# The last attention's keys and values made in the routing stages, a second PT buffer, and identity products at stage starts

## The chip, the cores and the metric

The kernel runs on one core of one Trainium2 chip, as one launch. A core has five engines that run side by side and wait for each other by semaphores: TensorE (PE: matrix products and transposes), VectorE (DVE), ScalarE (ACT), GpSimd (POOL) and SyncE (SP, here only DMA issues). The metric is the device time of one launch in microseconds (us). In the trace the clock that is granted to TensorE has two levels, 1.2 and 2.4 GHz, shown as 0.5 and 1.0.

## The reference

Four layers over x (64 x 64 x 128, so 4096 tokens of 128 channels) and a context of the same shape. Each layer adds an attention-like block and then a feed-forward block to the residual; a layer norm stands before every block. Layers 0 and 3 have the same attention, with 16 heads of width 8:

```python
qh = _split(q @ Wq.T + bq, 16)        # q: the normed rows
kh = _split(k @ Wk.T + bk, 16)        # k, v: the context
vh = _split(v @ Wv.T + bv, 16)
score = jnp.einsum('bhqd,bhkd->bhqk', qh, kh) / jnp.sqrt(8)
out = jnp.einsum('bhqk,bhkd->bhqd', jax.nn.softmax(score, axis=-1), vh)
return merge(out) @ Wo.T + bo
```

Keys and values come from the context alone, which is an input and the same in all layers. Layer 1 has a single-head attention, layer 2 an mLSTM; layers 0 to 2 have a feed-forward block of routed experts (each token goes to its two best of 8, 16 and 8 experts, layer 2 with a fallback), layer 3 a ternary one.

## The kernel before

Tokens are handled as 32 tiles of 128 rows (two sequences each) and as 8 groups of 4 tiles. The stages follow each other, each with its own buffers: `mha` (layer 0, about 0 to 176 us), routing and experts, the single-head attention, routing and experts, the mLSTM (to 887), routing (892 to 942) and experts (to 1087), `mha` again (layer 3, 1089.6 to 1276.4), and `quantised_ffn` (1282.8 to the end).

`mha` is written by hand as one loop over n for each engine; an engine runs its instructions in the order of the text. For tile j: `scores` (L540) multiplies queries QT by Km, the keys laid out per head, into one of two banks p_s; VectorE takes the largest (L438) and subtracts it (L444) into D; TensorE turns D in two halves (`turn`, L569) into the single bank p_t, of which ScalarE takes the exponential into PT (L349); `weigh` (L556) multiplies PT by the values V2, which carry a column of ones for the sums; VectorE takes the reciprocal (L449) and makes O (L455); `turn_back` (L576) and `output` (L562) give the result, which ScalarE copies to ysb (L343) and GpSimd adds to the residual (L310). Iteration n on TensorE holds scores(n+1), weigh(n-1), output(n-3), turn(n,0), turn_back(n-2), turn(n,1). PT is one buffer: the first exponential of tile j waits until weigh(j-1) is through (`act.wait_ge(o_ps, j)`), and turn_back(j) waits until result j-1 has been copied out.

Once per group, in one of the four iterations each, stand the product of the keys (L584, `keys`), of the values (L591, `values`), the turning of the normed rows (L601, `turn_rows`) and the product of the queries (L606, `queries`). All use the bank p_j, so each waits until ScalarE has copied the one before. ScalarE copies keys to KT, and SyncE spreads KT over Km with 16 DMAs per group, issued one after the other (L269). ScalarE copies the values with four activations (L372) into V2, a ring of three groups.

In layer 3 the input is not there yet: the experts' results lie in memory, and GpSimd gathers two rows of them for each token with indirect DMAs (L170), two for each tile, 13 tiles ahead in a ring. VectorE adds them to the residual (L182). GpSimd also takes the roots for the norm (L299). The loop of layer 3 further makes the ternary weights of the last stage on VectorE (L2003 to L2009).

A routing stage makes logits (TensorE), picks the best two (VectorE), counts tokens per expert with two products (L838, L839; once, or nine times in layer 2), computes places on VectorE, and then runs the rows' loop: 64 products (L844) whose operands VectorE makes just ahead. In `run_experts` GpSimd gathers a tile of rows (L1076), TensorE turns it (x, L1144), and two rounds of products follow (h, L1138; y, L1150).

## Time and profile before

| | us |
|---|---|
| median of 3 runs | 1413.78 (1413.57 to 1414.62) |
| the profiled execution | 1418.58 |
| its span in the trace | 1416.5 |
| TensorE busy | 1140.7 (81%) |
| VectorE busy | 925.8 (65%) |
| ScalarE busy | 726.6 (51%) |
| GpSimd busy | 591.3 (42%) |
| mean granted clock | 0.888 |

All times of rows are from the profiled execution, counted from the start of its span. The 2.1 us between its own time and the span lie around the first and last recorded instruction. A row of the timeline merges neighbouring instructions of one kind; its second column runs from the first start to the last end, and with matrix products the ends overlap the next start, so spacing from start to start tells more than the busy time. "Idle before" says how long the engine had nothing, and who released it.

### The profile page before, as it was taken

The page shows a single profiled execution, that of the slowest core. Times are in us where ns is not written, and L with a number is a line of the kernel's source. Part 1 is how long each engine was busy: PE and PEld are TensorE (multiplying, and loading weights), DVE is VectorE, ACT ScalarE, POOL GpSimd, SP SyncE. Part 2 cuts the span into 40 slices and gives each one's busy share as a digit, 9 for nine tenths or more (in the row PEclk, how much of TensorE's full clock was granted, in tenths as well). Part 3 has the DMA queues.
Part 4 walks back from the last instruction along what each step waited for, and adds up shares of the span by engine and source line. Part 5 has one row for each costly group of instructions (what it writes and reads, how often), then busy time and mean ns, then how long its engine had stood idle before and what let it go on. Part 6 is the DMA issues. An engine that isn't in the chain of part 4 may idle for free. (4 is left out here: it accounts for less than half of the span.)

```text
span 1416.5 us, 33030 instructions
## 1 busy us (share of the span) xinstructions
PE 1140.7 (81%) x10552; PEld 871.4 (62%) x10553; DVE 925.8 (65%) x2868; ACT 726.6 (51%) x1440; POOL 591.3 (42%) x655
## 2 busy tenths in 40 slices
PE   6999868999279848999554797459997589985998
PEld 3666558999146738999422464349997356651333
DVE  5766585666368595666664399675665698845774
ACT  3656445666145335666334565526663356644675
POOL 4221135453574115545376099324543777310000
PEclk9999968999689958999777899659998699996999
DMA  4232012222244212223556142202223322100000
GB/s 119 56 89 68 5 60 56 68 70 65 69 149 157 99 53 60 70 69 68 107 119 130 35 128 79 60 19 70 69 70 89 102 53 61 31 8 2 18 20 23
DMA packets 107590, 97.14 MB, mean 69 GB/s; under 512 B 28497, under 2 KB 89298, under 8 KB 107282
## 3 DMA queue, kind: packets, MB, share of 16 engines
q1 hardware_dynamic: 88818, 56.58, 15.0%
q0 software_dynamic: 13472, 27.37, 8.4%
q10 hardware_dynamic: 5184, 11.72, 2.4%
q8 instruction: 64, 1.05, 0.3%
q14 instruction: 52, 0.43, 0.1%
HBM read 68.07 MB, written 23.86 MB: 65 GB/s over the span
## 5 line engine op out<-in xcount | busy, mean ns | idle before, releaser
L1076 POOL DMA_INDIRECT L_ffn_e_xin<-normed_rows,L_ffn_row_token x224 | 211.6, 945 | 273.7 <-PE L_ffn_e_p_x L1144 187.3
L1113 DVE TENSOR_TENSOR L_ffn_e_hT<-L_ffn_e_p_h,L_ffn_w_b 128x512 f32<-128x512 f32 x224 | 155.0, 692 | 144.3 <-PE L_ffn_e_p_h L1138 143.9
L1138 PE MATMUL L_ffn_e_p_h<-L_ffn_e_xT,L_ffn_e_w 128*128 128x128 f32 x1792 | 242.4, 279 | 0.2 <-issue 0.2
L1150 PE MATMUL L_ffn_e_p_y<-L_ffn_w_w,L_ffn_e_hT 128*128 x1792 | 236.1, 275 | 0.0
L1138 PEld LDWEIGHTS L_ffn_e_p_h<-L_ffn_e_xT,L_ffn_e_w 128*128 128x128 f32 x1792 | 224.0, 196 | 0.3 <-issue 0.3
L1100 ACT ACTIVATE L_ffn_e_hT<-L_ffn_e_hT 128x512 f32<-128x512 f32 x224 | 141.2, 630 | 161.6 <-DVE L_ffn_e_hT L1113 157.4
L1150 PEld LDWEIGHTS L_ffn_e_p_y<-L_ffn_w_w,L_ffn_e_hT 128*128 128x128 f32 x1792 | 217.5, 192 | 0.1
L1096 ACT ACTIVATE L_ffn_e_w<-L_ffn_w_w 128x512 f32 x224 | 137.4, 617 | 86.4 <-PEq L89 74.6
L170 POOL DMA_INDIRECT L_xattn_rows<-expert_rows,slot_back x128 | 128.3, 1002 | 58.2 <-issue 35.0
L438 DVE TENSOR_REDUCE L_xattn_mx<-L_xattn_p_s 128x16 f32<-128x1024 f32 x64 | 78.3, 1224 | 71.3 <-PE L_xattn_p_s L540 71.0
L310 POOL TENSOR_TENSOR residual<-residual,L_xattn_ysb 128x128 f32<-128x128 f32 x64 | 29.2, 457 | 172.0 <-ACT L_xattn_ysb L343 171.9
L556 PEld LDWEIGHTS L_xattn_p_o<-L_xattn_V,L_xattn_PT 128*64 128x64 f32 x2048 | 66.4, 140 | 53.2 <-issue 49.0
L349 ACT ACTIVATE L_xattn_PT<-L_xattn_p_t 128x512 f32<-128x512 f32 x128 | 76.3, 596 | 42.0 <-PE L_xattn_p_t L569 38.6
L2263 PE MATMUL L_ffn_m_p_h<-L_ffn_w1t,L_ffn_m_xT 128*64 128x512 f32 x384 | 91.5, 612 | 0.0
L569 PE MATMUL L_xattn_p_t<-identity,L_xattn_D 128*128 128x128 f32 x512 | 80.6, 282 | 9.1 <-DVE L_xattn_D L444 6.6
L1124 DVE TENSOR_TENSOR L_ffn_e_y<-L_ffn_e_p_y,L_ffn_w_b 128x128 f32<-128x128 f32 x224 | 64.9, 290 | 28.0 <-PE L_ffn_e_p_y L1150 14.7
L540 PE MATMUL L_xattn_p_s<-L_xattn_Km,L_xattn_QT 64*64 64x512 f32 x512 | 72.1, 636 | 8.4 <-DMA L_xattn_Km<-L_xattn_KT 5.1
L569 PEld LDWEIGHTS L_xattn_p_t<-identity,L_xattn_D 128*128 128x128 f32 x512 | 60.4, 145 | 28.3 <-DVE L_xattn_D L444 19.6
L1144 PE MATMUL L_ffn_e_p_x<-identity,L_ffn_e_xin 128*128 128x128 f32 x224 | 63.0, 281 | 16.5 <-DMA L_ffn_e_xin<-normed_rows,L_ffn_row_token 16.5
L1198 POOL DMA_INDIRECT L_xattn_rows<-expert_rows,L_xattn_where x64 | 61.1, 954 | 36.0 <-issue 18.3
L444 DVE TENSOR_TENSOR L_xattn_D<-L_xattn_p_s,L_xattn_mx 128x1024 f32<-128x1024 f32 x64 | 75.6, 1181 | 0.1
L556 PE MATMUL L_xattn_p_o<-L_xattn_V,L_xattn_PT 128*64 128x18 f32 x2048 | 73.3, 214 | 2.9 <-DVE L_xattn_O L455 2.5
(354 smaller groups left out, 2058.7 us busy)
## 6 DMA issues: line engine op xcount, KB each, us to landing
expert_rows<-L_ffn_e_y SPq DMA_DIRECT2D x224, 64.0 KB, 1.6
L_xattn_cT<-in_ctxT_dram SPq DMA_DIRECT2D x32, 256.0 KB, 3.2
L_ffn_w_w<-in_L_ffn_w_dram SPq DMA_DIRECT2D x14, 512.0 KB, 4.5
normed_rows<-L_ffn_r_xn SPq DMA_DIRECT2D x24, 256.0 KB, 2.3
L_ffn_w_w<-in_L_ffn_w_dram ACTq DMA_DIRECT2D x8, 768.0 KB, 5.1
L_xattn_c<-in_ctx_dram SPq DMA_DIRECT2D x16, 256.0 KB, 5.2
L_xattn_Km<-L_xattn_KT SPq DMA_DIRECT2D x251, 16.0 KB
L_ffn_e_xin<-normed_rows,L_ffn_row_token POOLq DMA_INDIRECT x224
```

What stands on the lines that cost most here:

```text
L170: self.nc.gpsimd.indirect_dma_start(out=self.rows[:, slot, k, :], out_offset=None, in_=self.kit.expert_out[0:self.rows_there, :], in_offse ...
L349: nc.scalar.activation(PT[:, h * 512:(h + 1) * 512], p_t[:, :], ACT.Exp, scale=SCALE).then_inc(pT_ready, 1)
L438: nc.vector.tensor_reduce(mx[:, j % 2, :], by_head(j), AX.X, ALU.max).then_inc(mx_ready, 1)
L556: ins = nc.tensor.matmul(p_o[b * S:(b + 1) * S, i * VW:(i + 1) * VW], PT[:, i * P + b * S:i * P + (b + 1) * S], V2[:, g % V_RING * NB + t ...
L569: ins = nc.tensor.transpose(p_t[:, i * P:(i + 1) * P], D[j % 2][:, (4 * h + i) * P:(4 * h + i + 1) * P], kit.ident[:, :])
L1076: nc.gpsimd.indirect_dma_start(out=xin[:, i % D, :], out_offset=None, in_=kit.normed[:, :], in_offset=bass.IndirectOffsetOnAxis(ap=r.row_t ...
L1096: nc.scalar.activation(w1[(s + 3) % D][:, :], kit.W1[:, bass.ds(expert[u], 1), :].squeeze(1), ACT.Copy).then_inc(w1_ready, 1)
L1100: nc.scalar.activation(hidden, hidden, ACT.Gelu).then_inc(g_ready, 1)
L1113: nc.vector.tensor_tensor(hT[s][:, :, :], p_h[s % 2][:, :].rearrange("p (k t) -> p k t", t=P), kit.B1[:, bass.ds(expert[u + 2], 1), :].squ ...
L1138: ins = nc.tensor.matmul(p_h[s % 2][:, k * P:(k + 1) * P], w1[s][:, k * P:(k + 1) * P], xT[:, s, :], start=True, stop=True)
L1150: ins = nc.tensor.matmul(p_y[s % 2][:, 0:C], hT[(s + 2) % D][:, k, :], kit.W2[:, bass.ds(expert[u], 1), k, :].squeeze(1), start=(k == 0), ...
L2263: ins = nc.tensor.matmul(p_h[s][i * S:(i + 1) * S, :], xT[j // GT % 2][:, b + i, k:k + S], q.w1t[:, k, :], start=False, stop=(k == TAPS - ...
```

## The change

It has four parts.

1. The loop of `mha`, both layers. PT gets a second buffer, so the first exponential of tile j waits for weigh(j-2). TensorE's iteration becomes scores(n+1), turn_back(n-2), output(n-3), turn(n,0), queries, weigh(n-1), keys, values, turn_rows, turn(n,1). turn_back(j) waits for OT of tile j-1 and for result j-2; output(j) for result j-1. ScalarE's `turned` moves ahead of the first exponential, VectorE's `subtract` directly behind `largest`.
2. The keys and values of layer 3. A new class `LastKeys` makes them in the routing stages (groups 0 and 1 in the first, 2 to 4 in the second, 5 to 7 in the third): context and weights are loaded as the stage begins, the products stand between the counts and the rows' loop, the copies behind ScalarE's last exponentials, memsets of two values' buffers (128 x 1152 each) on GpSimd ahead of its wait for the picks, and SyncE stores 256 KB of keys and 590 KB of values per group in memory. In layer 3 the 16 DMAs of Km read the stored keys, and one DMA per group loads the values; the weights Wk and Wv, the context, KT, two products, five copies and the memset of V2 are gone there. `turn_rows` waits for the queries before instead of the values.
3. Identity products: `keep_busy` multiplies the identity by itself, 128 x 128, and nobody reads the result. Both attentions: 4 before the first turn, 2 before the first queries, 2 in each of the two iterations behind the last turn, 5 at the end. Layer 0 only: 6 before the first keys, 4 before the first values, 5 before the first scores. Layer 3 only: 56 before the first turn_rows. Others: 9 as each experts' stage begins, 8 and 28 at the end of the single-head attention and the mLSTM, 20 as the ternary stage begins.
4. Layer 0 keeps its keys' and values' products in its loop.

```diff
@@ mha, ScalarE @@
-                if h == 0 and j >= 1:
-                    act.wait_ge(o_ps, j)
-                nc.scalar.activation(PT[:, h * 512:(h + 1) * 512], p_t[:, :], ACT.Exp, scale=SCALE).then_inc(pT_ready, 1)
+                if h == 0 and j >= 2:
+                    act.wait_ge(o_ps, j - 1)
+                nc.scalar.activation(PT[j % 2][:, h * 512:(h + 1) * 512], p_t[:, :], ACT.Exp, scale=SCALE).then_inc(pT_ready, 1)
...
                 if tile(n - 3):
                     copy_y(n - 3)
+                if tile(n - 2):
+                    turned(n - 2)
                 if tile(n):
                     exponential(n, 0)
@@ mha, SyncE @@
+            def values(g):
+                if g == 1:
+                    sp.wait_ge(xn_ready, 1)
+                if g >= V_RING:
+                    sp.wait_ge(o_ps, GT * (g - V_RING) + GT)
+                slots = V2[:, g % V_RING * NB:(g % V_RING + 1) * NB].rearrange("p b i c -> p (b i c)")
+                sp.dma_start(slots, kit.values_far[g]).then_inc(values_in[g % V_RING], 16)
@@ mha, VectorE @@
                 if tile(n + 1):
                     largest(n + 1)
+                if tile(n + 1):
+                    subtract(n + 1)
                 if tile(n - 1):
                     inverse_sums(n - 1)
...
-                if tile(n + 1):
-                    subtract(n + 1)
@@ mha, TensorE @@
             def output(j):
                 pe.wait_ge(oT_ready, j + 1)
+                if j >= 1:
+                    pe.wait_ge(y_out, j)
...
             def turn(j, h):
+                if j == 0 and h == 0:
+                    keep_busy(kit, p_o, 4)
...
                 if j >= 1:
-                    pe.wait_ge(y_out, j)
+                    pe.wait_ge(oT_ready, j)
+                if j >= 2:
+                    pe.wait_ge(y_out, j - 1)
...
-                if g >= 1:
+                if far and g >= 2:
+                    pe.wait_ge(qT_ready, g)
+                elif g >= 1 and not far:
                     pe.wait_ge(v_ready, g + 1)
+                if g == 0 and results:
+                    keep_busy(kit, p_s[1], 56)
                 pe.wait_ge(xn_ready, g + 1)
...
-                if tile(n - 1):
-                    weigh(n - 1)
+                if tile(n - 2):
+                    turn_back(n - 2)
                 if tile(n - 3):
                     output(n - 3)
+                if n > TILES:
+                    keep_busy(kit, p_t, 2)
                 if tile(n):
                     turn(n, 0)
                 for g in due(n, "asked"):
                     queries(g)
-                if tile(n - 2):
-                    turn_back(n - 2)
+                if tile(n - 1):
+                    weigh(n - 1)
@@ LastKeys, TensorE @@
+        nc.tensor.matmul(self.p_k[i % 2][:, :], self.Wk[:, :], self.cT[i][:, :], start=True, stop=True).then_inc(self.k_ps, 1)
+        if i >= 2:
+            pe.wait_ge(self.v_made, i - 1)
+        for t in range(GT):
+            ins = nc.tensor.matmul(self.p_v[i % 2][:, t * C:(t + 1) * C], self.cT[i][:, t * P:(t + 1) * P], self.Wv[:, :], start=True, stop=True)
+        ins.then_inc(self.v_ps, 1)
@@ run_experts, TensorE @@
             pe.wait_ge(*experts)
+            keep_busy(kit, p_idle, 9)
```

TensorE, layer 3, two iterations near the loop's end without projections. p_s: scores, p_t: the turned half, p_o: weigh, p_y: turn_back (from the identity) and output (from Wo). Before:

```order
L540 MATMUL L3_xattn_p_s1<-L3_xattn_Km1,L3_xattn_QT1 64x512 x4
L556 MATMUL L3_xattn_p_o<-L3_xattn_V2,L3_xattn_PT 64x18 x16
L562 MATMUL L3_xattn_p_y<-L3_xattn_Wo,L3_xattn_OT 128x128
L569 MATMUL L3_xattn_p_t<-identity,L3_xattn_D0 128x128 x4
L576 MATMUL L3_xattn_p_y<-identity,L3_xattn_O0 128x128
L569 MATMUL L3_xattn_p_t<-identity,L3_xattn_D0 128x128 x4
```

Now, in the same place:

```order
L576 MATMUL L3_xattn_p_s1<-L3_xattn_Km1,L3_xattn_QT1 64x512 x4
L620 MATMUL L3_xattn_p_y<-identity,L3_xattn_O0 128x128
L602 MATMUL L3_xattn_p_y<-L3_xattn_Wo,L3_xattn_OT 128x128
L611 MATMUL L3_xattn_p_t<-identity,L3_xattn_D0 128x128 x4
L594 MATMUL L3_xattn_p_o<-L3_xattn_V2,L3_xattn_PT1 64x18 x16
L611 MATMUL L3_xattn_p_t<-identity,L3_xattn_D0 128x128 x4
```

weigh has moved between the two turns, and turn_back ahead of output.

TensorE, layer 3, the end of the loop. Before:

```order
L556 MATMUL L3_xattn_p_o<-L3_xattn_V2,L3_xattn_PT 64x18 x16
L562 MATMUL L3_xattn_p_y<-L3_xattn_Wo,L3_xattn_OT 128x128
L576 MATMUL L3_xattn_p_y<-identity,L3_xattn_O0 128x128
L562 MATMUL L3_xattn_p_y<-L3_xattn_Wo,L3_xattn_OT 128x128
L576 MATMUL L3_xattn_p_y<-identity,L3_xattn_O1 128x128
L562 MATMUL L3_xattn_p_y<-L3_xattn_Wo,L3_xattn_OT 128x128
```

Now:

```order
L620 MATMUL L3_xattn_p_y<-identity,L3_xattn_O0 128x128
L602 MATMUL L3_xattn_p_y<-L3_xattn_Wo,L3_xattn_OT 128x128
L594 MATMUL L3_xattn_p_o<-L3_xattn_V2,L3_xattn_PT1 64x18 x16
L620 MATMUL L3_xattn_p_y<-identity,L3_xattn_O1 128x128
L602 MATMUL L3_xattn_p_y<-L3_xattn_Wo,L3_xattn_OT 128x128
L92 MATMUL L3_xattn_p_t<-identity 128x128 x2
L602 MATMUL L3_xattn_p_y<-L3_xattn_Wo,L3_xattn_OT 128x128
L92 MATMUL L3_xattn_p_t<-identity 128x128 x7
```

The turn_back of tile 30 stands ahead of the last weigh, and behind that weigh only one turn_back is left.

TensorE, first routing stage, from the counts to the first rows of the rows' loop (p_rows). Before, and then now:

```order
L838 MATMUL L0_ffn_r_p_tot<-L0_ffn_r_both,ones16 128x256
L839 MATMUL L0_ffn_r_p_not<-L0_ffn_r_both,not_earlier16 128x256
L844 MATMUL L0_ffn_r_p_rows<-L0_ffn_r_token_at0,L0_ffn_r_at_row0 128x72 x8
L844 MATMUL L0_ffn_r_p_rows<-L0_ffn_r_token_at1,L0_ffn_r_at_row1 128x72 x8
L844 MATMUL L0_ffn_r_p_rows<-L0_ffn_r_token_at0,L0_ffn_r_at_row0 128x72 x8
```

```order
L994 MATMUL L0_ffn_r_p_not<-L0_ffn_r_both,not_earlier16 128x256
L806 MATMUL L0_ffn_r_p_x0<-L0_ffn_r_cT0,L0_ffn_r_Wk 128x512
L810 MATMUL L0_ffn_r_p_l0<-L0_ffn_r_Wv,L0_ffn_r_cT0 128x128 x4
L806 MATMUL L0_ffn_r_p_x1<-L0_ffn_r_cT1,L0_ffn_r_Wk 128x512
L810 MATMUL L0_ffn_r_p_l1<-L0_ffn_r_Wv,L0_ffn_r_cT1 128x128 x4
L1003 MATMUL L0_ffn_r_p_rows<-L0_ffn_r_token_at0,L0_ffn_r_at_row0 128x72 x8
```

Two groups of keys' and values' products now stand between the counts and the loop; in the other two routing stages it is three.

## Rows read from the trace of the kernel before

**Rows 1.** Windows: length, busy (instructions) of PE, PEld, DVE, ACT, POOL; clock, DMA, GB/s

```profile
1090.00:1176.30 86.30, 62.29 (x595) 38.13 (x596) 68.71 (x149) 37.67 (x83) 66.74 (x72) 0.79 0.34 90
1176.30:1212.60 36.30, 35.64 (x440) 23.58 (x440) 32.20 (x75) 23.03 (x55) 24.36 (x29) 1.00 0.23 57
1212.60:1249.00 36.40, 35.68 (x444) 23.67 (x445) 26.51 (x52) 23.12 (x55) 7.19 (x12) 1.00 0.10 21
```

**Rows 2.** Timeline of PE, last attention, one iteration without projections

```profile
1257.60 1.09 PE L540 MATMUL L_xattn_p_s<-L_xattn_Km,L_xattn_QT 64*64 64x512 f32 x8
1258.62 1.11 PE L556 MATMUL L_xattn_p_o<-L_xattn_V,L_xattn_PT 128*64 128x18 f32 x32
...
1261.37 0.63 PE L569 MATMUL L_xattn_p_t<-identity,L_xattn_D 128*128 128x128 f32 x4 [0.46 <-DVE L_xattn_D L444]
1261.92 0.66 PE L540 MATMUL L_xattn_p_s<-L_xattn_Km,L_xattn_QT 64*64 64x512 f32 x4
```

**Rows 3.** Timeline of PE, first attention, an iteration with keys

```profile
111.67 1.09 PE L540 MATMUL L_xattn_p_s<-L_xattn_Km,L_xattn_QT 64*64 64x512 f32 x8 [0.28 <-issue]
...
114.81 1.08 PE L584 MATMUL L_xattn_p_j<-L_xattn_cT,L_xattn_Wk 128*128 128x512 f32 x2
115.73 0.60 PE L569 MATMUL L_xattn_p_t<-identity,L_xattn_D 128*128 128x128 f32 x4
116.27 1.09 PE L540 MATMUL L_xattn_p_s<-L_xattn_Km,L_xattn_QT 64*64 64x512 f32 x8
```

**Rows 4.** Timeline of DVE, last attention, its first tile and a later one

```profile
1117.01 1.23 DVE L438 TENSOR_REDUCE L_xattn_mx<-L_xattn_p_s 128x16 f32<-128x1024 f32 x1 [3.80 <-PE L_xattn_p_s L540]
1118.27 1.23 DVE L444 TENSOR_TENSOR L_xattn_D<-L_xattn_p_s,L_xattn_mx 128x1024 f32<-128x1024 f32 x1
...
1182.07 1.23 DVE L438 TENSOR_REDUCE L_xattn_mx<-L_xattn_p_s 128x16 f32<-128x1024 f32 x1 [0.38 <-PE L_xattn_p_s L540]
1183.21 0.25 DVE L449 RECIPROCAL L_xattn_rs<-L_xattn_p_o 128x16 f32<-128x16 f32 x1
```

**Rows 5.** Timeline of all engines, end of the last attention

```profile
1271.59 0.29 DVE L455 TENSOR_TENSOR L_xattn_O<-L_xattn_p_o,L_xattn_rs 128x128 f32<-128x128 f32 x1
...
1273.82 0.45 PE L576 MATMUL L_xattn_p_y<-identity,L_xattn_O 128*128 128x128 f32 x1 [0.46 <-ACT L_xattn_ysb L343]
...
1275.97 0.45 POOL L310 TENSOR_TENSOR residual<-residual,L_xattn_ysb 128x128 f32<-128x128 f32 x1 [1.70 <-ACT L_xattn_ysb L343]
```

**Rows 6.** Timeline of all engines, start of the last attention

```profile
1094.71 2.94 DVE L494 MEMSET L_xattn_V<- 128x3456 f32 x1 [0.67 <-issue]
...
1095.27 0.94 POOL L170 DMA_INDIRECT L_xattn_rows<-expert_rows,slot_back  x1 [0.30 <-issue]
...
1109.20 3.92 POOL L170 DMA_INDIRECT L_xattn_rows<-expert_rows,slot_back  x1 [0.30 <-issue]
...
1109.62 1.11 PE L601 MATMUL L_xattn_p_t<-identity,L_xattn_xn 128*128 128x128 f32 x4 [10.19 <-ACT L_xattn_xn L382]
...
1122.28 1.05 POOL L299 TENSOR_TENSOR L_xattn_rstd<-L_xattn_var,minus_half 128x4 f32<-128x4 f32 x1 [1.66 <-DVE L_xattn_var L475]
```

**Rows 7.** Timeline of PE, start of the first attention

```profile
19.71 2.53 PE L540 MATMUL L_xattn_p_s<-L_xattn_Km,L_xattn_QT 64*64 64x512 f32 x16 [2.67 <-DMA L_xattn_Km<-L_xattn_KT]
...
24.31 1.91 PE L591 MATMUL L_xattn_p_j<-L_xattn_Wv,L_xattn_cT 128*128 128x128 f32 x8
```

**Rows 8.** Timeline of PE, rows' loops of routing 0 and 2

```profile
203.59 10.62 PE L844 MATMUL L_ffn_r_p_rows<-L_ffn_r_token_at,L_ffn_r_at_row 128*128 128x72 f16 x64 [7.22 <-DVE L_ffn_r_token_at L975]
...
930.60 2.58 PE L844 MATMUL L_ffn_r_p_rows<-L_ffn_r_token_at,L_ffn_r_at_row 128*128 128x72 f16 x16 [8.67 <-DVE L_ffn_r_token_at L975]
```

**Rows 9.** Timeline of PE at the first experts' start, and the window around

```profile
220.91 1.92 PE L1138 MATMUL L_ffn_e_p_h<-L_ffn_e_xT,L_ffn_e_w 128*128 128x128 f32 x8
...
216.50:226.00 9.50, 5.81 (x27) 5.55 (x28) 4.12 (x14) 5.01 (x8) 7.22 (x8) 0.51 0.17 45
```

**Rows 10.** Timeline of PE, start of the ternary stage

```profile
1290.99 1.11 PE L2290 MATMUL L_ffn_m_p_x<-identity,L_ffn_m_xq 128*128 128x128 f32 x4 [15.47 <-ACT L_ffn_m_xq L2220]
```

190 lines of the change are left out of this document (151 added, 39 removed).

## The prediction

> **What bounds the kernel now.** I read the granted clock and busy time by stretch first, then TensorE's own timeline, then VectorE's and GpSimd's where TensorE waits. The last layer's attention has three parts [rows 1]. From 1090 to 1176.3 TensorE is busy 62.29 of 86.30 us at a mean clock of 0.79; GpSimd is busy 66.74 us there, and after each of its fetches stand 0.30 us in which it issues (some 48 of them, 14.4 us), so GpSimd has only about 5 us left: the fetches of expert results set this part. From 1176.3 to 1212.6 TensorE is busy 35.64 of 36.30 and VectorE 32.20. From 1212.6 to 1249 TensorE alone is full (35.68 of 36.40). The first layer's attention looks like the last kind. Where an iteration has no projection in it, TensorE stands still for 0.46 us between two turns, because the second waits for the exponentials of the first (p_t is one bank); the period is 1261.92 - 1257.60 = 4.32 us [rows 2]. Where a keys' product stands in that gap, nothing waits: 116.27 - 111.67 = 4.60 us, less the product's 115.73 - 114.81 = 0.92, leaves 3.68 us of pure work for one tile [rows 3]. Stages begin at the lower clock, 1.2 GHz: turning the first rows of the last attention takes 1.11 us [rows 6].
>
> **The tile loop where nothing else is in it.** The new order puts weigh(n-1), busy 1.11 us [rows 2], between the two turns, and turn_back and output between scores and the first turn. The exponentials (0.6 us) and the copies now run beside these, so 4.32 goes to 3.68. I take 0.64 for each of the four last iterations with scores of an attention, and 0.6 for the fifth without scores (the same gap): 3.2, twice 6.4 us. At the low end only the larger part of the idle 0.46 goes (3.9 in all), at the high end 7.5. ScalarE now does copy_y, turned and exponential in this order: the copy can start once output has run (about 1.5 us into the iteration), so the exponentials end at 1.5 + 0.28 + 0.36 + 0.6 = 2.8 us and weigh at 3.1. That margin of 0.3 us is the thinnest cover in the change.
>
> **First attention, tiles 3 to 26.** Its iterations with keys, values and rows have no gap to close. The iteration with queries waits 0.28 us for the copy of the queries before its scores [rows 3]; queries now stand before weigh, so that wait goes. Six groups of about 0.15: 0.9 us, between 0 and 2.4 (0.4 a group).
>
> **Tails.** Before, the last turn_back waits for the copy of the previous result, and starts at 1273.82, though its input was there 1.7 us earlier; the final add ends at 1276.42 [rows 5]. With turn_back bound one tile more loosely it follows its own input. 1.9 us each, in both attentions 3.8 (2.0 to 4.4). The pairs of identity products after it lie in the wait for OT.
>
> **Start of the first attention.** After waiting 2.67 us for keys TensorE runs at the lower clock: four value products take 1.91 us [rows 7], where the rows at 2.4 GHz have about 1. With the 6, 5, 2 and 4 identity products in those waits the clock stays at 2.4 GHz: the turns, values and scores from 23.4 to 27.6 (about 5.0 us) take half. I take 1.9 of the 2.5, since VectorE's steps don't shrink; between 0 and 2.9.
>
> **Last attention.** Per group go the keys' and the values' products (0.92 and 0.90), five copies on ScalarE, and the 256 KB load; added are a 590 KB load of values, and keys come from memory instead of from KT. SyncE issues values(g) before keys(g); 16 issues took 10.7 us before and the gate of keys(g) is five iterations ahead (over 17 us), so I cost that at nothing; if it were late it would be the whole lateness, once a group. VectorE now does subtract directly behind the reduction. Directly behind each other reduction and subtraction start 1.26 us apart; with the reciprocal between them the next one starts after 1.14 [rows 4], and reciprocal and O lose their overlap in the same way, so I price VectorE at +0.25 us a tile.
> - 1176.3 to 1212.6 (8 tiles): VectorE 32.2 + 8 x 0.25 = 34.2 is above TensorE's 8 x 3.68 + 2 x 1.48 = 32.4. So 36.3 goes to 34.2: -2.1 (-1 to -3.5).
> - 1212.6 to 1249 (8 tiles): 8 x 3.68 + 2 x 1.48 = 32.4 by TensorE, 16.75 for the first four by VectorE: 33.0 in all, -3.4 (-2 to -4.5).
> - 1090 to 1176.3: the 56 identity products run in the 10.19 us before turn_rows [rows 6] and the 9 before. Four such products take 1.91 us at the lower clock [rows 7], so 0.48 each and 0.24 at the higher; ten at 0.48 and 46 at 0.24 are 15.9 us, to about 1106, before xn is ready at 1109.6. Then turning, queries and scores up to 1117 (6.9 us, most of it TensorE and copies) shrink by about 2.2. The next waits of GpSimd, as the 1.66 us before its root [rows 6], shrink with it, and KT and V copies no longer stand before queries' copies: 2.2 more. -4.4, between 0 (fetches pace all of it) and -8.
>
> The Trainium skill, page "SBUF — State Buffer", section "SBUF: two separate sides", says that a VectorE operation which holds the shared port keeps GpSimd from writing the descriptors of its own DMAs. By that rule the 2.94 us memset of V2, which the change drops, would have held up a fetch, and its removal would bring 2.9 us more. The row of a fetch beside it shows 0.94 us after the usual 0.30 [rows 6], so this one did not, and I take nothing; a fetch of 3.92 us at 1109.20 beside the memset of Km, which stays, is as the rule has it.
>
> **Routing and experts.** In the routing stages TensorE idles 7.22 and 8.67 us before the rows' loop [rows 8]. Two groups of products are 2 x 2 us at 2.4 GHz or 2 x 4.1 at 1.2; three are 6 to 12.4. In routing 0 they fit or end 0.6 late, in routing 2 they fit or end 3.7 late; I take 0 for both, +1 to +5 as the upper end. ScalarE's copies come after its last exponentials, GpSimd's memsets (2304 elements, 2.0 us by the 3456 in 2.94) before its long wait, the stores beside the rows' loop. At an experts' start the products start with the stage, at about 216.5 [rows 9]; nine at 0.48 end at 220.8, so the first h starts some 0.8 late, but at full clock: some 4.9 us of work at the lower clock (h from 220.91, 1.92 each, and a mean clock of 0.51 up to 226 [rows 9]) become 2.45. Net -1.6, less some for fetches at 1.25 a tile: -1.3, three times: -4.0 (+2.4 to -6.5).
>
> **Ternary stage.** 20 products fall into TensorE's 15.47 us of waiting [rows 10], and the 1.11 us behind it gets shorter: -0.5 (+1.5 to -1). The 8 and 28 products at other ends: 0, their stages end on VectorE and ScalarE later.
>
> **Sum.** 6.4 + 0.9 + 3.8 + 1.9 + 2.1 + 3.4 + 4.4 + 4.0 + 0.5 = 27.4 us. The profiled execution took 1418.58 us (span 1416.5), so 1391.2 for a like one; the median of the runs is 4.8 us lower, 1413.78, so 1386.4.
>
> **Rivals.**
> 1. The loop does not tighten. ScalarE's exponentials end after weigh, and the fetches pace the last attention's first 86 us. Then half of the 6.4 and half of the 5.5 go, and all of the 4.4: 1386.4 + 10.4 = 1397. For it: a margin of 0.3 us, GpSimd's near-full stretch. Against: ScalarE idles over a third of the loop.
> 2. More than forecast. GpSimd's waits vanish altogether (-8 instead of -4.4), the rows' loops and experts run at full clock (-6.5), and TensorE's rows are shorter without waits. 1386.4 - 10 = 1376.
> 3. Slower. The identity products stay at 1.2 GHz and stand on the path: 56 x 0.48 = 26.9 us from 1090 delays xn's turning by 7.3, each experts' start by 1.0, the ternary stage by 1.5, the pieces in both loops' starts 2.6, and the routing products 5.1; 19.5 us of cost, and no starts' gains. From the point where the loop and the tails bring less than 19.5 it is slower than before; with their low ends (about 10 to 14) that is 1413.8 + 19.5 - 13 = 1420. For it: no row shows a run of products without a result. Against: the clock is 1.00 over stretches in which a good part of TensorE's work is 128x128 against the identity [rows 1, 2].
> 4. The change does not do what it says: keys' and values' loads land late and TensorE waits for them instead. It would return the last attention's gain without its tail (about 10): 1397 as well, and I count it with the first.
>
> **How the numbers follow.** Forecast 1386.4 (1380 to 1393): 0.55. Rivals 1 and 4 (1393 to 1401): 0.22. Rival 2 (1372 to 1380): 0.14. Rival 3: 0.06 slower; 0.03 ends between. Changes within 0.2% (2.8 us, about what a measurement of this kernel tells from none) are called the same: faster 0.91, same 0.03, slower 0.06. The range 1373 to 1400 leaves out rival 3 and the edges of 1 and 2.
>
> **What would show it.** Right: pure iterations near 3.7 us between scores in both attentions; the last attention about 15 us shorter, the first about 8; a clock of 1.00 from 1110 on; a rows' loop that starts where it did; the last turn_back under 1 us after O. Wrong: an idle before the second turn that names PT; TensorE's turn of rows after 1110 in the last attention; idle before weigh on values; idle on TensorE before scores on keys; a first h of an expert stage over 1 us later at the lower clock.

## The result, and the profile after

The changed kernel took **1405.4 us** (median of four runs, 1401.7 to 1406.8), the kernel before beside it 1413.7 (1413.6 to 1414.6): a ratio of 0.9929 with a 95% interval of 0.9906 to 0.9952. It is faster by 8.3 us by the medians (10 by the ratio), where 27.4 were forecast; the time lies above the range of 1373 to 1400. The profiled execution took 1406.8 us with a span of 1404.9, so profile against profile (1418.6 before) it is 11.8 us. All stages begin behind a barrier, so their lengths can be told apart, from the first instruction of one to the first of the next:

| stage | before, us | after, us | difference | forecast |
|---|---|---|---|---|
| first attention | 177.4 | 165.0 | -12.4 | -7.9 |
| three routings | 38.5, 45.4, 51.3 | 38.6, 45.9, 51.4 | +0.7 | 0 |
| three experts' stages | 146.9, 161.2, 146.7 | 146.9, 161.9, 145.4 | -0.6 | -4.0 |
| single-head attention | 124.3 | 129.7 | +5.4 | 0 |
| mLSTM | 197.9 | 198.8 | +0.9 | 0 |
| last attention | 193.1 | 186.4 | -6.7 | -15.0 |
| ternary stage | 133.7 | 134.9 | +1.2 | -0.5 |

So the last attention gave less than half of what was forecast, and some 8 us went elsewhere. The first attention seems to have given more than forecast, but 4.0 of its 12.4 us are a matter of the profile before (see e5 below). The last attention's three parts, with the columns of [rows 1] (length; busy time of PE, PEld, DVE, ACT, POOL; clock, DMA share, GB/s). They end at the same tiles as there, 12, 20 and 28:

```profile
1083.50:1170.40 86.90, 69.33 (x679) 48.65 (x679) 67.98 (x142) 28.93 (x63) 67.00 (x72) 0.84 0.37 106
1170.40:1208.90 38.50, 31.71 (x425) 20.63 (x424) 37.38 (x77) 18.44 (x44) 26.13 (x29) 1.00 0.26 74
1208.90:1241.10 32.20, 31.36 (x421) 20.57 (x421) 27.41 (x53) 18.45 (x44) 7.14 (x11) 1.00 0.11 32
```

The first part is 86.9 us long as before (86.7 from the stage's start). The second, with VectorE busy for 37.38 of 38.50 us and TensorE for only 31.71, has become 2.2 us longer, and VectorE is the bound in it. The third is 32.2 us, 4.2 shorter. What I called a bare iteration has no idle time any more; three successive starts of scores in TensorE's timeline, which answer to [rows 2], are 3.57 us apart, where they were 4.32:

```profile
1241.10 1.09 PE L576 MATMUL L_xattn_p_s<-L_xattn_Km,L_xattn_QT 64*64 64x512 f32 x8
...
1244.67 1.09 PE L576 MATMUL L_xattn_p_s<-L_xattn_Km,L_xattn_QT 64*64 64x512 f32 x8
...
1248.24 1.09 PE L576 MATMUL L_xattn_p_s<-L_xattn_Km,L_xattn_QT 64*64 64x512 f32 x8
```

The end of the last attention, against [rows 5]: from the last O to the start of the last add are 1263.14 - 1260.66 = 2.48 us, where it was 4.38.

```profile
1260.66 0.29 DVE L490 TENSOR_TENSOR L_xattn_O<-L_xattn_p_o,L_xattn_rs 128x128 f32<-128x128 f32 x1
...
1261.01 0.33 PE L620 MATMUL L_xattn_p_y<-identity,L_xattn_O 128*128 128x128 f32 x1 [0.69 <-DVE L_xattn_O L490]
...
1263.14 0.46 POOL L344 TENSOR_TENSOR residual<-residual,L_xattn_ysb 128x128 f32<-128x128 f32 x1 [0.66 <-ACT L_xattn_ysb L377]
```

The start of the last attention on TensorE, against [rows 6]: the 56 identity products (112 instructions) end at 1097.94, TensorE then stands for 6.71 us, the clock falls, and the rows are turned in 1.11 us as before. Two more products and the queries run at the lower clock as well.

```profile
1083.57 14.37 PE L92 MATMUL L_xattn_p_s<-identity 128*128 128x128 f32 x112 [3.02 <-PEq L105]
1104.66 1.11 PE L648 MATMUL L_xattn_p_t<-identity,L_xattn_xn 128*128 128x128 f32 x4 [6.71 <-ACT L_xattn_xn L416]
...
1106.55 2.05 PE L657 MATMUL L_xattn_p_o<-L_xattn_xnT,L_xattn_Wq 128*128 128x512 f32 x2
```

The first attention's start, against [rows 7]: the scores take 1.95 instead of 2.53 us, and the values' products that stand in [rows 7] at 24.31 with 1.91 us take 1.06 here, at 24.11. The first group's values' products, at 11.04, still run at the lower clock (10.82 and 2.05 us in the kernel before).

```profile
11.04 1.96 PE L636 MATMUL L_xattn_p_j<-L_xattn_Wv,L_xattn_cT 128*128 128x128 f32 x8 [0.51 <-ACT L_xattn_KT L395]
...
19.93 1.95 PE L576 MATMUL L_xattn_p_s<-L_xattn_Km,L_xattn_QT 64*64 64x512 f32 x16 [2.06 <-issue]
...
24.11 1.06 PE L636 MATMUL L_xattn_p_j<-L_xattn_Wv,L_xattn_cT 128*128 128x128 f32 x8
```

The clock at 24 us is not the identity products' doing alone: in the second profile of the kernel before (e5), which has none, the same values' products take 1.06 us too, at 25.11.

Routing 0 and the first experts' start, against [rows 8, 9]. The rows' loop starts 26.2 us into the routing, as before, with the idle time ahead of it down from 7.22 to 2.27 us: the keys' and values' products are hidden. At the experts' start nine products take 4.03 us, and the first h is at 2.4 GHz, 4.75 us after the start instead of 5.0. The mean clock over 9.5 us there is 0.80 instead of 0.51.

```profile
191.19 10.63 PE L1003 MATMUL L_ffn_r_p_rows<-L_ffn_r_token_at,L_ffn_r_at_row 128*128 128x72 f16 x64 [2.27 <-DVE L_ffn_r_token_at L1134]
...
203.60 4.03 PE L92 MATMUL L_ffn_e_p_idle<-identity 128*128 128x128 f32 x18 [1.45 <-PEq L105]
...
208.35 1.06 PE L1299 MATMUL L_ffn_e_p_h<-L_ffn_e_xT,L_ffn_e_w 128*128 128x128 f32 x8
```

```profile
203.60:213.10 9.50, 8.56 (x53) 7.79 (x53) 5.00 (x16) 5.77 (x9) 6.79 (x7) 0.80 0.17 43
```

The ternary stage's start, against [rows 10]: the first turn is 8.2 us into the stage as before, and takes 0.66 instead of 1.11 us.

```profile
1269.96 7.45 PE L92 MATMUL L_ffn_m_p_y<-identity 128*128 128x128 f32 x40 [5.71 <-PEq L105]
1278.17 0.66 PE L2453 MATMUL L_ffn_m_p_x<-identity,L_ffn_m_xq 128*128 128x128 f32 x4 [0.77 <-ACT L_ffn_m_xq L2383]
```

**Where VectorE loses its time.** Timeline of all engines in the first part of the last attention. L198 adds the gated expert rows to the residual, four instructions of 0.35 us when nothing is beside them:

```profile
1150.36 4.50 DVE L198 SCALAR_TENSOR_TENSOR residual<-L_xattn_rows,gate,residual 128x128 f32<-128x128 f32 x4
...
1151.91 1.28 POOL L339 TENSOR_TENSOR residual<-residual,L_xattn_bo 128x512 f32<-128x512 f32 x1
...
1153.14 0.45 POOL L344 TENSOR_TENSOR residual<-residual,L_xattn_ysb 128x128 f32<-128x128 f32 x1
...
1153.55 1.15 POOL L2204 TENSOR_TENSOR L_xattn_t_rest<-L_xattn_t_conv_b,L_xattn_t_part 128x512 f32<-128x512 f32 x1
...
1154.91 1.21 DVE L473 TENSOR_REDUCE L_xattn_mx<-L_xattn_p_s 128x16 f32<-128x1024 f32 x1
...
1157.58 0.29 DVE L490 TENSOR_TENSOR L_xattn_O<-L_xattn_p_o,L_xattn_rs 128x128 f32<-128x128 f32 x1
...
1157.93 0.33 PE L620 MATMUL L_xattn_p_y<-identity,L_xattn_O 128*128 128x128 f32 x1 [2.90 <-DVE L_xattn_O L490]
```

Here the four take 4.50 us instead of 1.26 (3.58 of them are the last add's, from 1151.27 on), and they end at 1154.86, just behind the last of three GpSimd operations in a row (the output bias of four tiles at L339, a result at L344, a preparation of the ternary weights at L2204, over at 1154.70). VectorE's reduction for the next tile begins only then, its O comes at 1157.58, and TensorE, which has nothing else to do before its turn back, waits 2.90 us. The same line summed over the last attention, as groups of instructions (count, busy us, mean ns, idle time before them), before and after:

```profile
L182 DVE SCALAR_TENSOR_TENSOR residual<-L_xattn_rows,gate,residual 128x128 f32<-128x128 f32 x64 | 23.7, 408 | 6.0 <-DMA L_xattn_rows<-expert_rows,slot_back 5.4
```

```profile
L198 DVE SCALAR_TENSOR_TENSOR residual<-L_xattn_rows,gate,residual 128x128 f32<-128x128 f32 x64 | 28.2, 477 | 11.0 <-DMA L_xattn_rows<-expert_rows,slot_back 10.4
```

64 instructions cost 23.7 us before and 28.2 after. The VectorE operation that makes the shift of the rows is held in the same way; in the kernel before, one was seen to end with the bias's operation, at 1212.66:

```profile
1211.39 1.27 POOL L305 TENSOR_TENSOR residual<-residual,L_xattn_bo 128x512 f32<-128x512 f32 x1
...
1211.72 0.95 DVE L481 SCALAR_TENSOR_TENSOR L_xattn_shift<-L_xattn_mv,L_xattn_rstd 128x4 f32<-128x4 f32 x1
```

Stalls can be added up from the single instructions: of each add what it takes over 0.35 us, of each operation on the shift what it takes over 0.155. In the whole last attention they are 5.9 and 5.8 us in the two profiles of the kernel before, 10.2 and 10.6 in those of the changed kernel, and 0.6 where GpSimd's bias operation is taken away up to tile 19 or throughout (e6, e9, e12; 0.3 in e7). From tile 12 to 20, where VectorE is the bound, the length follows them one for one. The starts of the scores and the single instructions of seven profiles give:

| | before | after | e10 | e11 | e1 | e4 | e8 |
|---|---|---|---|---|---|---|---|
| tiles 12 to 20, us | 36.32 | 38.44 | 38.75 | 38.43 | 38.46 | 38.37 | 36.63 |
| stalls in them, us | 0.81 | 3.46 | 3.83 | 3.46 | 3.47 | 3.39 | 1.68 |
| the rest | 35.5 | 35.0 | 34.9 | 35.0 | 35.0 | 35.0 | 35.0 |

In the kernel before TensorE is the bound there, and the stalls cost nothing; in the others each microsecond of them is one of the stretch. GpSimd's operations are the same in these six. In e8 GpSimd comes to the bias operation of one group only when the adds are over, and they are not held:

```profile
1168.42 1.26 DVE L198 SCALAR_TENSOR_TENSOR residual<-L_xattn_rows,gate,residual 128x128 f32<-128x128 f32 x4
...
1170.32 1.28 POOL L339 TENSOR_TENSOR residual<-residual,L_xattn_bo 128x512 f32<-128x512 f32 x1
```

### The profile page after: what moved, and what is told of

Same layout as the page of the kernel before. It is cut to its first block and busy times, and to the rows that moved or that the text cites. A ratio compares the mean times of both kernels' runs of the same rounds, so it can differ in the third digit from the quotient of the medians.

```text
span 1404.9 us, 33845 instructions
## 1 busy us (share of the span) xinstructions
PE 1183.2 (84%) x10909; PEld 919.2 (65%) x10921; DVE 938.9 (67%) x2865; ACT 722.6 (51%) x1440; POOL 600.9 (43%) x673
## 3 DMA queue, kind: packets, MB, share of 16 engines
q8 instruction: 68, 1.11, 0.3%
## 5 line engine op out<-in xcount | busy, mean ns | idle before, releaser
L1299 PE MATMUL L_ffn_e_p_h<-L_ffn_e_xT,L_ffn_e_w 128*128 128x128 f32 x1792 | 237.3, 275 | 0.7 <-ACT L_ffn_e_w L1256 0.3
L1299 PEld LDWEIGHTS L_ffn_e_p_h<-L_ffn_e_xT,L_ffn_e_w 128*128 128x128 f32 x1792 | 218.4, 192 | 1.2 <-issue 1.1
L2426 PE MATMUL L_ffn_m_p_h<-L_ffn_w1t,L_ffn_m_xT 128*64 128x512 f32 x384 | 91.2, 610 | 2.5 <-ACT L_ffn_m_xT L2390 1.0
L344 POOL TENSOR_TENSOR residual<-residual,L_xattn_ysb 128x128 f32<-128x128 f32 x64 | 29.8, 465 | 137.0 <-ACT L_xattn_ysb L377 136.9
L594 PEld LDWEIGHTS L_xattn_p_o<-L_xattn_V,L_xattn_PT 128*64 128x64 f32 x2048 | 66.3, 140 | 19.0 <-issue 18.7
L611 PEld LDWEIGHTS L_xattn_p_t<-identity,L_xattn_D 128*128 128x128 f32 x512 | 60.1, 145 | 12.4 <-issue 5.9
L1279 DVE COPY L_ffn_e_xT<-L_ffn_e_p_x 128x128 f32<-128x128 f32 x224 | 63.0, 281 | 6.3 <-PE L_ffn_e_p_x L1305 6.3
```

The source lines that it names most:

```text
L594: ins = nc.tensor.matmul(p_o[b * S:(b + 1) * S, i * VW:(i + 1) * VW], PT[j % 2][:, i * P + b * S:i * P + (b + 1) * S], V2[:, g % V_RING * ...
L611: ins = nc.tensor.transpose(p_t[:, i * P:(i + 1) * P], D[j % 2][:, (4 * h + i) * P:(4 * h + i + 1) * P], kit.ident[:, :])
L1299: ins = nc.tensor.matmul(p_h[s % 2][:, k * P:(k + 1) * P], w1[s][:, k * P:(k + 1) * P], xT[:, s, :], start=True, stop=True)
L2426: ins = nc.tensor.matmul(p_h[s][i * S:(i + 1) * S, :], xT[j // GT % 2][:, b + i, k:k + S], q.w1t[:, k, :], start=False, stop=(k == TAPS - ...
```

## The experiments

All ran beside the kernel before, whose medians were 1413.2 to 1415.7 us. The table holds the median and the ratio to the kernel before with its interval, the first attention, the last attention with its parts (start to tile 8, 8 to 20, 20 to 28, 28 to its end, by the starts of the scores), and the busy time of VectorE's 64 adds of expert rows in it. Where a label has no interval there is one run.

| kernel | us | ratio (interval) | first | last | to 8 | 8-20 | 20-28 | end | adds |
|---|---|---|---|---|---|---|---|---|---|
| before, first profile | 1413.7 | | 177.4 | 193.1 | 67.9 | 55.1 | 36.3 | 33.8 | 23.7 |
| e5_before_again | 1414.5 | | 173.4 | 191.3 | 66.5 | 54.8 | 36.3 | 33.7 | 23.7 |
| after | 1405.4 | 0.9929 (0.9906-0.9952) | 165.0 | 186.4 | 66.7 | 58.7 | 32.2 | 28.8 | 28.2 |
| e10_after_again | 1404.5 | | 163.5 | 193.2 | 69.0 | 63.2 | 32.2 | 28.8 | 28.4 |
| e1_no_identity | 1407.0 | 0.9955 (0.9937-0.9972) | 169.2 | 188.8 | 68.7 | 58.7 | 32.2 | 29.2 | 28.2 |
| e2_loop_only | 1405.3 | 0.9932 (0.9916-0.9949) | 167.5 | 192.5 | 66.2 | 62.1 | 34.8 | 29.4 | 28.0 |
| e3_dve_order | 1401.5 | 0.9902 (0.9879-0.9924) | 164.8 | 188.4 | 68.9 | 57.1 | 32.6 | 29.8 | 25.0 |
| e4_no_far_keys | 1403.5 | 0.9932 (0.9910-0.9954) | 164.6 | 190.8 | 67.5 | 59.6 | 34.9 | 28.8 | 27.5 |
| e6_bias_on_pe | 1401.7 | 0.9901 (0.9885-0.9917) | 164.9 | 187.4 | 65.0 | 53.7 | 35.7 | 33.0 | 20.4 |
| e7_both | 1408.8 | 0.9950 (0.9933-0.9968) | 167.4 | 193.5 | 65.1 | 54.7 | 36.5 | 37.2 | 19.9 |
| e8_84_products | 1402.9 | | 167.0 | 184.1 | 66.5 | 56.5 | 32.3 | 28.8 | 26.6 |
| e9_bias_split | 1395.0 | 0.9871 (0.9840-0.9903) | 165.2 | 180.9 | 65.0 | 53.7 | 33.4 | 28.8 | 20.4 |
| e12_split_no_far | 1411.9 | 0.9975 (0.9954-0.9996) | 167.7 | 199.4 | 74.4 | 59.1 | 37.1 | 28.8 | 20.3 |

Two columns tell how far one profile can be trusted: the kernel before took 177.4 and 173.4 us for its first attention, and the changed kernel 186.4 and 193.2 for its last. Differences of 4 us in one stage of one profile, without a row that explains them, are no evidence. Much of this is TensorE's clock. The first part of the last attention (start to tile 12) takes 93.4 us in e10 at a mean granted clock of 0.76, where the changed kernel's first profile has 86.9 at 0.84, with VectorE busy for the same 68 us:

```profile
1074.40:1167.80 93.40, 75.91 (x679) 52.48 (x679) 68.33 (x142) 29.24 (x63) 67.51 (x72) 0.76 0.33 99
```

**e5_before_again** is the kernel before once more.

> The kernel before, unchanged, one more profile. In its first profile the single-head attention took 124.3 us and TensorE's clock stayed up to its end; in the changed kernel and in all four experiments so far it took 126.6 to 129.7 us, with the clock at the lower level for 4 to 14 us between 462 and 486 us. If that is chance: 124 to 130 here, and falls of the clock in busy stretches somewhere. If the change causes it: 124.3 again and none after 418 us in that stage.

Its first attention is 4.0 us shorter than in the profile on which I predicted, so of the 12.4 us that this stage seemed to gain, 8.4 are the change's. Its last attention is 191.3. The single-head attention takes 124.3 us again.

**e1_no_identity** leaves out every identity product.

```diff
 def keep_busy(kit, bank, products):
-    for _ in range(products):
-        kit.nc.tensor.matmul(bank[:, 0:P], kit.ident[:, :], kit.ident[:, :], start=True, stop=True)
+    return
```

> The changed kernel without any identity products; the computation is complete. Theory A (the lost gain lies in VectorE's and GpSimd's pace in the last attention; the identity products give a little at the first attention's start and at the experts' starts, 2 to 4 us in all, and the 56 in the last attention give nothing, since the clock had fallen again before the first rows were turned): 1406 to 1410. Theory B (the identity products cost what the loop gains, being on the path or making the clock fall later): 1398 to 1403, faster than the changed kernel. If the fall of the clock for 13.7 us in the middle of the single-head attention, seen in the changed kernel's profile and not before, is caused by the identity products, the single-head stage takes 124.3 us here again and not 129.7; if it is chance, either can be.

The median is 1407.0, 1.6 us above the changed kernel and with overlapping intervals. The first attention is 4.2 us longer and the last 2.4; the experts' stages are the same within 1.5. Neither difference is larger than that between two profiles of one kernel. In the first attention it lies in tiles 8 to 16, which take 4.7 us longer with the clock at a mean of 0.83 over tiles 12 to 16; such a fall in this stage is also in e2, e7, e8 and e12, three of which have the identity products. If the identity products are worth anything it is about 2 us, and these runs don't tell it from nothing.

**e2_loop_only** is that, and the last attention makes its own keys and values again. The new order of the loop is left.

```diff
-        far = tag == LAST
+        far = False
...
-        last_keys = LastKeys(kit, tag, sb, sem, p_x, p_l[0:2])
-        made = range(len(last_keys.groups))
+        made = range(0)
...
-            last_keys.load(sp)
-            last_keys.stored(sp)
-            last_keys.blank(pool)
```

> Only the new order of the loop and the second PT buffer, in both attentions: no identity products, keys and values of the last attention made in its own loop as before. The computation is complete. Theory A: the first attention takes 165 to 168 us instead of 177.4 (its gain is all the loop's but for 1.5 at the start), the last one 189 to 193 instead of 193.1; in all 1402 to 1406. If the stored keys and values are what brings the last attention's gain, it takes 193 or more here.

1405.3 us, and 167.5 and 192.5 for the two attentions, as expected: the order of the loop alone has the whole gain of the change. To within the 3 us or so that the intervals leave, the far keys and values and the identity products together added nothing to it.

**e4_no_far_keys** takes the far keys alone away, with the same edit as in e2, and keeps the identity products.

> The changed kernel, with the last attention's keys and values made in its own loop as before, and nothing of them in the routing stages. The computation is complete. Theory A: the last attention's first 22 tiles are as long as in the changed kernel within 2 us, since they go by VectorE and the fetches; its later tiles are 0.92 + 0.90 us a group slower, 3 to 4 us in all; routing stages 0.1 to 0.6 shorter. 1408 to 1410. Rival D (the stored keys and values, 590 KB a group, hold up the fetches and cost as much as they save): the last attention as long as in the changed kernel or shorter, and 1402 to 1406.

1403.5 us against 1405.4, within the spread; theory A had 1408 to 1410. The median falls into the range of rival D, but D's sign, a last attention no longer than before, is not there: it is 190.8, 4.4 us longer, as A had it. The products that the last attention is spared do shorten its tiles 20 to 28, where TensorE is the bound (34.9 to 32.2 us); from 8 to 20 this gives 59.6 against 58.7 and 63.2. In tiles 12 to 20, where the stalls make VectorE the bound, the far keys bring nothing: 38.4 us with them and without.

**e3_dve_order** puts VectorE's subtraction of the last attention behind the reciprocal again, as in the kernel before.

```diff
+                old = far
...
-                if tile(n + 1):
+                if tile(n + 1) and not old:
                     subtract(n + 1)
                 if tile(n - 1):
                     inverse_sums(n - 1)
...
+                if tile(n + 1) and old:
+                    subtract(n + 1)
```

> The changed kernel, with VectorE's order of before in the last attention alone (reciprocal between the reduction and the subtraction). The computation is complete. Theory A (VectorE is the bound there from tile 3 to tile 22, and 0.25 us a tile is the price of the new order): the last attention 2 to 5 us shorter than 186.4, so 181 to 184. Rival C (the reciprocal now waits for a weigh that stands later in TensorE's iteration, and holds up the subtraction behind it): 2 us or more longer, most of it in tiles 23 to 31, where an iteration goes from 3.57 to 4 us or more.

The adds fall to 25.0 us, tiles 8 to 20 to 57.1, and the median to 1401.5; tiles 20 to 28 and the end become 0.4 and 1.0 us longer, since a bare iteration is 3.67 us again. The last attention is 188.4 us, where theory A had 181 to 184; so this forecast failed. In tiles 12 to 20, which take 39.6 us, VectorE is busy for only 34.6, and TensorE's mean clock is 0.91 where it is 1.00 in the changed kernel, so this profile can't price the order. The interval of the ratio overlaps the changed kernel's. The group of adds:

```profile
L198 DVE SCALAR_TENSOR_TENSOR residual<-L_xattn_rows,gate,residual 128x128 f32<-128x128 f32 x64 | 25.0, 427 | 10.5 <-DMA L_xattn_rows<-expert_rows,slot_back 9.8
```

The stalls are 6.6 us in all, where the changed kernel has 10.2. So part of what VectorE lost was how the new order lets its operations fall beside GpSimd's, not the loss of overlap that I had priced.

**e6_bias_on_pe** takes GpSimd's bias operation out of the last attention. TensorE adds the bias by a product of one row behind the output product.

```diff
-                if (g := group_at(n, 1 if results else 3)) is not None:
+                if (g := group_at(n, 3)) is not None and not results:
                     add_bias(g)
...
-                nc.tensor.matmul(p_y[:, P:P + C], OT[:, :], W["Wo"][:, :], start=True, stop=True).then_inc(y_ps, 1)
+                if results:
...
+                    nc.tensor.matmul(p_y[:, P:P + C], OT[:, :], W["Wo"][:, :], start=True, stop=False)
+                    nc.tensor.matmul(p_y[:, P:P + C], kit.ones[0:1, :], bo[0:1, :], start=False, stop=True).then_inc(y_ps, 1)
```

> The changed kernel with GpSimd's eight additions of the output bias (128 x 512, 1.27 us each) out of the last attention: TensorE adds the bias to p_y by a product of a row of ones with the bias row, behind output. The computation is complete. Theory A2 (VectorE's operations with two SBUF inputs stand still until GpSimd's tensor operation beside them ends, as at 1170.54 and 1189.62, and such stalls of 10.4 us in all land on the path because VectorE is the bound): the stalls fall to under 5 us, tiles 4 to 20 take 3 to 6 us less than the changed kernel's 80.7, the last attention 182 to 184. Rival: the stalls are waits for fetched rows, and come back at the same places: 185 or more.

With the constant rest in the table above, this is the run on which the cause stands. The 64 adds fall from 28.2 to 20.4 us, the stalls from 10.2 to 0.6, tiles 8 to 20 from 58.7 to 53.7 and tiles 4 to 20 from 80.7 to 73.8, more than the 3 to 6 us of theory A2. Its last attention, 182 to 184 forecast, is 187.4 all the same. For where TensorE is the bound the product costs more than its 0.48 us; TensorE's timeline shows two starts of scores 4.13 us apart instead of 3.57:

```profile
1244.47 1.09 PE L579 MATMUL L_xattn_p_s<-L_xattn_Km,L_xattn_QT 64*64 64x512 f32 x8
...
1245.97 0.48 PE L609 MATMUL L_xattn_p_y<-L_xattn_bo,ones 1*128 1x128 f32 x2
...
1248.60 1.09 PE L579 MATMUL L_xattn_p_s<-L_xattn_Km,L_xattn_QT 64*64 64x512 f32 x8
```

The twelve such products from tile 20 on, with a fall of the clock at 1260.6 behind them, give back there 7.7 us (35.7 + 33.0 against 32.2 + 28.8), where 6.7 had been won up to tile 20. So this profile's last attention is 1.0 us longer than the changed kernel's. The median is 3.7 us lower, but the intervals of the two ratios overlap, and no stage shows where it comes from.

**e7_both** has the edits of e3 and of e6.

> VectorE's order of before in the last attention, and the bias on TensorE. The computation is complete. If both effects are real and VectorE is the bound: the last attention 178 to 182 us, 1396 to 1401 in all, faster than both kernels.

1408.8 us and 193.5 for the last attention, 7 and 6.1 above e6: the forecast of 1396 to 1401 failed. Of the 6.1 us, 4.2 come behind tile 28, where TensorE's clock fell with the last tile still to do (a turn back takes 0.33 us at 1255.78 and 0.47 at 1263.76). Tiles 8 to 28 take 91.2 us against 89.4: with GpSimd's bias operation gone, VectorE's old order brings nothing and costs a little. VectorE's own saving is there: with no stall in either, it is busy in tiles 12 to 20 for 32.0 us in the old order and 33.5 in the new one (e6), 0.19 us a tile. The rest of the difference between the medians is not explained.

**e8_84_products** has 84 identity products instead of 56 before the first rows.

> 84 identity products instead of 56 before the last attention's first turn of rows, so that they end less than a microsecond before the normed rows are ready. The computation is complete. The clock is then 2.4 GHz when the rows are turned: turning takes 0.65 instead of 1.11 us, the queries' product 1.1 instead of 2.05, the first scores start 24.0 to 24.8 us after the stage begins instead of 26.0. By theory A (fetches and VectorE set the pace behind it) that lead is gone by tile 8; by the prediction's reasoning it stays to the end, 1.5 us.

TensorE's timeline shows that they now fill the wait and that the rows are turned at 2.4 GHz:

```profile
1081.94 20.62 PE L92 MATMUL L_xattn_p_s<-identity 128*128 128x128 f32 x168 [3.77 <-PEq L105]
1103.08 0.66 PE L648 MATMUL L_xattn_p_t<-identity,L_xattn_xn 128*128 128x128 f32 x4 [0.51 <-ACT L_xattn_xn L416]
```

The scores of the first tile come 1.4 us earlier into the stage and those of tile 4 2.3 us, but those of tile 8 at 66.5 instead of 66.7 us. GpSimd's 42nd fetch starts 67.2 us into the stage here and 67.4 in the changed kernel, so its pace did not follow the lead, and took it back by then, as theory A had it. The last attention is still 2.3 us shorter (184.1); 1.8 of it are the stall that did not happen in tiles 12 to 20, which is a matter of how GpSimd's and VectorE's operations happened to fall.

**e9_bias_split** has the product of one row for tiles 0 to 19, where VectorE is the bound, GpSimd's operation from tile 20 on, where TensorE is, and 84 identity products.

```diff
-                if (g := group_at(n, 1 if results else 3)) is not None:
+                if (g := group_at(n, 1 if results else 3)) is not None and not (results and g < 5):
...
             def output(j):
+                on_pe = results and j < 5 * GT
...
-                    keep_busy(kit, p_s[1], 56)
+                    keep_busy(kit, p_s[1], 84)
```

> In the last attention the output bias of tiles 0 to 19 is added by a product of one row behind the output product on TensorE, and by GpSimd's tensor operation from tile 20 on; 84 identity products instead of 56 before the first rows. Theory A (VectorE is held up beside GpSimd's add_bias in the part where VectorE is the bound, and the one-row product costs 0.56 us only where TensorE is the bound): tiles 4 to 20 take about 74 us instead of 80.7, as with the bias on TensorE throughout, tiles 20 to 31 about 42.9 us as in the changed kernel, so the last attention takes 177 to 181 us (186.4 in the changed kernel), and the median falls by 4 to 8 us, to 1397 to 1401. Theory B (the fetches of expert results set the pace up to tile 20, whatever VectorE does, and the gain of the run with the bias on TensorE came from elsewhere): tiles 4 to 20 stay at about 80 us and the median at 1402 to 1406.

**1395.0 us**, 10.4 below the changed kernel and the lowest of all; theory A had 1397 to 1401. Tiles 4 to 20 take 118.7 - 42.7 = 76.0 us, not quite 74, tiles 12 to 20 take 35.8 as in e6, and the last attention 180.9, within A's range. That is 5.5 us below the changed kernel's first profile and 12.3 below its second (e10). Against the first, the other 7 us of the profile's gain lie mostly in the single-head attention (3.1) and the mLSTM (4.4), which this edit doesn't touch; so between 5 and 12 of the microseconds are its own. Its windows and the group of adds:

```profile
1076.30:1159.20 82.90, 76.21 (x755) 55.66 (x758) 62.13 (x143) 29.50 (x63) 63.70 (x70) 0.91 0.37 112
1159.20:1195.00 35.80, 35.77 (x440) 23.19 (x444) 33.49 (x79) 19.24 (x45) 22.43 (x26) 1.00 0.25 79
1195.00:1228.40 33.40, 33.40 (x432) 21.85 (x436) 27.48 (x53) 18.83 (x44) 7.13 (x11) 1.00 0.10 31
```

```profile
L198 DVE SCALAR_TENSOR_TENSOR residual<-L_xattn_rows,gate,residual 128x128 f32<-128x128 f32 x64 | 20.4, 355 | 11.8 <-DMA L_xattn_rows<-expert_rows,slot_back 11.3
```

In the second part VectorE is busy for 33.49 us and TensorE, with its eight products of one row, is full. The first part is 82.9 us, 3.8 shorter than before, where I had forecast 4.4. A GpSimd operation beside a VectorE operation that reads PSUM cost nothing here: the operation on the ternary weights, which was one of the three in the stall above, runs beside the subtraction of the maxima, and the adds behind it take their 1.26 us.

```profile
1143.84 1.22 DVE L482 TENSOR_TENSOR L_xattn_D<-L_xattn_p_s,L_xattn_mx 128x1024 f32<-128x1024 f32 x1
1144.04 1.16 POOL L2214 TENSOR_TENSOR L_xattn_t_rest<-L_xattn_t_conv_b,L_xattn_t_part 128x512 f32<-128x512 f32 x1
...
1145.47 1.26 DVE L198 SCALAR_TENSOR_TENSOR residual<-L_xattn_rows,gate,residual 128x128 f32<-128x128 f32 x4
```

**e12_split_no_far** is e9 with the far keys taken away, as in e2.

> The kernel with the bias product up to tile 19 and 84 identity products, but with the last attention's keys and values made inside it again, as in the kernel before. With the stalls of VectorE gone, what the far keys and values are worth is no longer hidden under them. Theory A (they take four keys' and four values' products, 4 x 0.92 and 4 x 1.0 us, and their copies off TensorE's full part): last attention about 185 to 188 us instead of 180.9, the routing stages 0 to 1 us shorter, median 1398 to 1401 against 1394.95. Theory B (TensorE waits there for VectorE or the fetches anyway, so the products cost nothing): last attention 181 to 182 us and median 1394 to 1396.

1411.9 us, and 199.4 for the last attention, more than either theory had. Against e9, 9.4 us are the start: the products are now behind the first keys and values in TensorE's order and run until 1108.4, so the rows are turned in the 29th us of the stage, where e4 with 56 had them in the 22nd.

```profile
1089.22 19.22 PE L92 MATMUL L_xattn_p_s<-identity 128*128 128x128 f32 x168
1108.28 0.60 PE L658 MATMUL L_xattn_p_t<-identity,L_xattn_xn 128*128 128x128 f32 x4
```

The rest is a clean reading. From tile 8 to 28 it takes 96.2 us, and e9 87.1: five groups of keys and values, 9.1 us, which is 1.8 a group and what their products take (0.92 by [rows 3], and 0.90). With GpSimd's bias operation in place the same step gives 94.5 (e4) or 96.9 (e2) against 90.9, 95.4, 90.9 and 88.8 us (the changed kernel twice, e1, e8), so about 4 in the mean, over pairs from -0.9 to 8.1. Tiles 12 to 20 show it best: without stalls they take 35.8 us with the far keys (e9) and 39.3 without (e12), with the stalls 38.4 either way (the changed kernel, e4). So the far keys are worth what their products take wherever TensorE is the bound, and the stalls hid that in this stretch.

**e10_after_again** and **e11_later_start** look at the clock. In the changed kernel the single-head attention, of which nothing was changed, was 5.4 us longer. e10 is the changed kernel again; e11 has a memset ahead of everything, which shifts the stages behind the first attention by some 17 us (12 were meant):

```diff
         kit = Kit(nc, A, ctx)
+        with ExitStack() as first:
+            idle = first.enter_context(nc.sbuf_tensor("idle", [P, 14336], FP32))
+            nc.vector.memset(idle[:, :], 0.0)
+            nc.all_engine_barrier()
```

> The changed kernel once more, profiled. Theory A (the fall of TensorE's granted clock near 463 us, in the middle of busy work of the single-head attention, belongs to this program's timing): it is there again within a few us, and the single-head attention takes 127 to 130 us. Theory B (chance): no fall between 455 and 480 us, and the stage takes about 124.5 us as in both profiles of the kernel before.

> The changed kernel with about 12 us of idle VectorE memset put ahead of everything, so that every stage begins as late as in the kernel before; span longer by about 12 us. Theory A (where the clock falls in busy stretches hangs on when the stage stands in the program's time): the single-head attention takes about 124.5 us and has no fall in its middle. Theory B (it hangs on the order of work inside or on chance, not on the time): the fall stays at the same place of the stage, some 12 us later on the clock, and the stage takes 127 to 130 us.

The windows are the 16 us from 111.5 us after the start of the single-head attention on, in the kernel before, the changed one, e10 and e11:

```profile
474.30:490.30 16.00, 12.23 (x91) 9.95 (x92) 9.78 (x57) 2.81 (x6) 1.78 (x2) 0.95 0.01 4
```

```profile
462.00:478.00 16.00, 15.27 (x70) 12.39 (x66) 5.62 (x13) 1.01 (x2) 0.00 (x0) 0.57 0.00 1
```

```profile
459.80:475.80 16.00, 13.68 (x88) 11.21 (x88) 8.20 (x42) 2.22 (x5) 1.10 (x2) 0.89 0.04 10
```

```profile
478.60:494.60 16.00, 14.84 (x73) 11.97 (x74) 5.73 (x16) 1.18 (x3) 0.00 (x0) 0.58 0.01 3
```

TensorE is busy for 15.27 of 16 us with a mean clock of 0.57 in the changed kernel: the clock is at the lower level for 13.7 us from 463.3 on, in the middle of busy work, and the same work takes longer. In the 13.3 us before the fall TensorE was busy for 12.4, and from 455 on without a wait of more than 0.9 us. In the same program, e10, it was busy for 12.4 of the same 13.3 us too; the clock fell 6 us later, for 3.4 us, and the stage takes 125.4 us instead of 129.7, which is neither theory's case in full. Shifted by 17 us, e11, it is 0.58 again, at the same place of the stage (130.4 us). So neither the time since the start nor the program alone decides it. The identity products don't either: without any (e1) the stage takes 127.0. What stays open is why both profiles of the kernel before have 124.3 us there and all twelve of changed kernels between 125.4 and 130.4. No run here tells chance from a cause before that stage.

## Why the prediction was wrong

The direction was right, and so were the bare iterations and the tails. The step that failed is the term "VectorE 32.2 + 8 x 0.25 = 34.2" of the last attention, which left out the time that VectorE stands still beside GpSimd: 3.5 us in those eight tiles, so that they took 38.4. With it failed the starts: the gain up to tile 12 of the last attention (4.4 forecast, nothing measured) and that of the experts' stages (4.0 forecast, 0.6 measured).

- **Bare iterations**, 4.32 to 3.68: 3.57 measured. Rival 1's condition, that the exponentials end late, did not come about: TensorE has no wait left there.
- **First attention, tiles 3 to 26**: I took 0.15 us a group. Against e5, tiles 4 to 20 are 1.5 and 1.3 us shorter for two groups each, so 0.7. This was my largest error to the good side: I looked for closed gaps only in bare iterations and found one wait of 0.28 us, but a group went from 18.2 to 17.5. The 0.28 and four times the 0.11 us by which an iteration came out below 3.68 make 0.7; that this is the rest of it is an estimate.
- **Tails**: 1.9 us each forecast; 4.38 - 2.48 = 1.90 measured in the last attention, a little of it the clock's, which was at the lower level in [rows 5] (turn back 0.45 us) and isn't now (0.33). Bare iterations and tail together, from tile 28 to the end, give 5.0 us there (33.8 to 28.8) for 5.1 forecast. In the first attention they give 3.8 (from 29.3 in e5 to 25.5), with the clock lower near the end in both; in e10, where it stays up, the end takes 24.3.
- **Start of the first attention**: 1.9 forecast, 1.0 at most (scores of tile 4 at 34.8 instead of 35.8 and 35.1 us). The stretch from 23.4 to 27.6 did run at the higher clock, as forecast, but it did so in e5 as well, without identity products: against e5, tile 4 gained 0.3 us. The first group's values' products ran at 1.2 GHz in spite of the four identity products before them.
- **Tiles 12 to 20 of the last attention**, -2.1 forecast, +2.2 measured. This is the step that failed, "VectorE 32.2 + 8 x 0.25 = 34.2". The 0.25 a tile was nearly right: e7 against e6 gives 0.19. What was missing is that VectorE stands still beside GpSimd. The 32.2 held 0.8 us of it, which cost nothing while TensorE was the bound; in the new order it grew to 3.5, and once VectorE is the bound all of it is on the path. VectorE was busy for 37.38 us, 3.2 more than I had. Without the stalls the stretch comes to 35.0 (the table above), so some 0.8 of the miss is not theirs.
- **Tiles 20 to 28**: -3.4 forecast, -4.2 measured.
- **Up to tile 12**: -4.4 forecast, nothing measured. Two terms failed. First, the 56 products took 14.37 us instead of 15.9 and the rows were turned 21.1 us into the stage (20.0 before), so TensorE stood for 6.7 us between, where my own numbers had 3.6, and the clock fell again. My sum let products that end too early shorten what comes behind the wait; with 84 (e8) the lead of about 2 us is there and is lost by tile 8. Second, "GpSimd's waits shrink, 2.2 more" left out the stalls: tiles 8 to 12 take 20.2 us instead of 18.7, with 3.2 us of stalls, among them that at 1150, instead of 0.9. The sign that I had named, a clock of 1.00 from 1110 on, did not come either: the mean is 0.82 and 0.84 over tiles 0 to 4 and 4 to 8, 0.92 over 8 to 12. In e9, almost without stalls and with 84 products, this part gives 3.8.
- **Experts' starts**, -4.0 forecast, -0.6 in sum. The clock came as I said (0.80 for 0.51, h in 1.06 for 1.92 us), and the first y starts 8.9 us into the stage instead of 10.3, the 1.4 us that I had forecast. By the ninth h 0.7 of it is left, after waits of 0.34 us for weights and 0.39 for a fetch, and at the end of the stage nothing (146.9 us both). What takes the rest is not shown; I had let the lead of the start stand to the end, as if TensorE alone set the pace.
- **Ternary stage**, -0.5 forecast, +1.2 measured; its first turn comes when it did. **Routing**, 0 forecast, +0.7. (Two groups at 1.2 GHz would have ended 8.2 - 7.22 = 1.0 us late, not 0.6; the sum doesn't use it.)
- **The rest**, 6.3 us in the single-head attention and the mLSTM, was in no term. Of that e10 shows 4.3 to be a matter of the single run.
- **Far loads** (rival 4): keys and values were never late. 16 issues of keys from memory take 5.65 us on SyncE's queue instead of 10.75 from SBUF:

```profile
1087.95 5.65 SPq L290 DMA_DIRECT2D L_xattn_Km<-last_keys  x16
```

```profile
1097.32 10.75 SPq L269 DMA_DIRECT2D L_xattn_Km<-L_xattn_KT  x16
```

The Trainium skill, page "SBUF — State Buffer", section "SBUF: two separate sides", says of the port pair that VectorE and GpSimd share that it is an exclusive lock: a VectorE operation with two SBUF inputs and a GpSimd operation that reads SBUF don't run beside each other, and whichever starts first holds the pair for its whole duration. The rows agree in what blocks what: the adds, with two inputs in SBUF, stand still until GpSimd's last operation is over at 1154.70, and the subtraction, with one input in PSUM, does not. They don't show the order of starts so plainly. In the kernel before, GpSimd's operation starts at 1211.39 and the shift that it holds at 1211.72; but in the changed kernel the held add is recorded from 1151.27 on, 0.63 us before GpSimd's first tensor operation (1151.91), and it stays held over all three.

I had cited this page of the Trainium skill, and looked only for its effect on GpSimd's fetches; its other half was the one that mattered here, and [rows 1] with 32.20 us of VectorE gave no hint of it without a row by row look at the adds, whose mean in the kernel before was already 408 ns, with 0.35 us when undisturbed. What I drew from it about the memsets was my own step: the section of the Trainium skill names operations in a two-port mode and operations with two SBUF inputs, and a memset has no input. The traces are mixed on it: in all 14 profiles the fetch beside the second memset of Km takes 3.92 us and ends some 0.96 us behind the memset, while the fetches beside the first memset of Km and beside that of V2 take 0.94 or 0.95. Why is open.

## What to carry to other kernels

Before an engine is made the bound by taking work from another, look at the mean of each of its operations against the shortest: what it loses to its neighbours was free and will be paid, and a new order can make it more (5.9 us here became 10.2). A spare engine's elementwise operations on SBUF aren't free beside VectorE's adds. Moved into a product where TensorE had room, and left on GpSimd where VectorE had, they gave with 28 more identity products 10 us in the median, about as much as the change itself (8 to 10 us). Identity products raised the clock of the real work only where they lasted until less than a microsecond before it (0.51 and 0.77 us, against 6.71), and ahead of a stretch whose pace is set by fetches the lead was gone again after eight tiles.

## What the runs showed of the hardware

- VectorE's instructions with two SBUF inputs can be held until GpSimd's tensor operations in a row are over: 4.50 us instead of 1.26, and at 1170.54 and 1189.62 in the same attention 3.04 instead of 1.26 and 1.83 instead of 0.15. In the second profile of the changed kernel, at the same place:

```profile
1143.60 4.45 DVE L198 SCALAR_TENSOR_TENSOR residual<-L_xattn_rows,gate,residual 128x128 f32<-128x128 f32 x4
...
1144.45 1.28 POOL L339 TENSOR_TENSOR residual<-residual,L_xattn_bo 128x512 f32<-128x512 f32 x1
...
1145.68 0.46 POOL L344 TENSOR_TENSOR residual<-residual,L_xattn_ysb 128x128 f32<-128x128 f32 x1
1146.10 1.15 POOL L2204 TENSOR_TENSOR L_xattn_t_rest<-L_xattn_t_conv_b,L_xattn_t_part 128x512 f32<-128x512 f32 x1
```

- Products of the identity by itself raise the clock: nine of them take 4.03 us, and the products behind them run at 2.4 GHz. The clock can also fall while TensorE is busy (12.4 of 13.3 us before the fall at 463.3), to the lower level for 13.7 us in one execution and for 3.4 in another of the same program.
- A product of one row by 128 columns in fp32 takes 0.48 us and lengthens an iteration that is bound by TensorE by 0.56.
- The same program's stages differ by up to 7 us between two profiles (186.4 and 193.2), while its whole time differs by 2.
